# Attention scores from f32 queries and keys in place of f16 halves, in a fused transformer layer

**Trace summary.** How to read it: one execution, slowest core, us unless ns; L and a number is a source line. 1 busy time by engine, 2 the same in 40 slices (tenths; PEclk the granted TensorE clock), 3 DMA queues, 4 the chain that set the end, 5 groups by cost and what they waited for, 6 DMA issues and landing times.

```text
span 770.2 us, 13835 instructions
## 1 busy us (share of the span) xinstructions
PE 585.1 (76%) x4211; PEld 394.0 (51%) x4245; DVE 550.0 (71%) x945; ACT 483.8 (63%) x1223; POOL 380.5 (49%) x336
## 2 busy tenths in 40 slices
PE   4945998899897878898777777520799999999900
PEld 3423665566674655675445565320466666666600
DVE  5687988889989999888989877998233333333346
ACT  3758899899897877898777787743133333333321
POOL 1476568776566668577587541574022222222224
PEclk9969999999999999999999998855799999999965
DMA  9710020000100000200000054653111111111163
GB/s 328 231 46 0 2 56 1 1 1 1 43 7 2 1 29 28 56 2 1 0 29 29 1 169 160 205 186 109 33 53 49 53 54 49 54 52 50 41 200 127
DMA packets 35063, 48.93 MB, mean 64 GB/s; under 512 B 5310, under 2 KB 26176, under 8 KB 34753
## 3 DMA queue, kind: packets, MB, share of 16 engines
q1 hardware_dynamic: 31600, 39.85, 16.6%
q0 software_dynamic: 3408, 8.41, 3.1%
HBM read 32.63 MB, written 12.60 MB: 59 GB/s over the span
## 4 chain that ended last, share of the span: by engine, by line
DVE 30%; PE 30%; ACT 18%; issue 11%; DMA 4%; POOL 3%; SPq 3%; POOLq 0%; ACTq 0%; DVEq 0%
ACT exps L845 10%; DVE q_s L1125 5%; PE score L514 3%; DVE neg_max L1187 3%; DVE arot L1092 3%; PE o_ps L514 3%; PE o_ps L515 2%; PE o_ps L516 2%; PE t_ps L729 2%; PE score L515 2%; PE y L514 2%; PE score L516 2%; PE y L515 2%; PE y L516 2%; POOL routed L1364 2%
## 5 line engine op out<-in xcount | busy, mean ns | idle before, releaser
L1388 POOL TENSOR_TENSOR zrot<-zrot,sin_s 128x512 f32<-128x512 f32 x80 | 112.5, 1415 | 33.1 <-ACT zrot L822 33.1
L845 ACT ACTIVATE exps<-score,neg_max 128x128 f32<-128x128 f32 x256 | 90.5, 367 | 59.5 <-DVE neg_max L1187 59.2
L1427 POOL DMA_INDIRECT results<-q_s,hT x39 | 38.4, 985 | 161.0 <-ACT q_s L930 161.0
L1374 POOL TENSOR_TENSOR arot<-arot,zrot 128x512 f32<-128x512 f32 x65 | 86.3, 1328 | 53.9 <-DVE arot L1092 52.7
L1379 POOL TENSOR_TENSOR probs<-exps,inv_sum 128x256 f32<-128x256 f32 x64 | 61.0, 953 | 85.4 <-DVE inv_sum L1220 85.3
L514 PE MATMUL ring<-hT,region 128*128 128x512 f16 x160 | 64.0, 400 | 50.1 <-DVE arot L1092 45.2
L676 PE MATMUL y<-region,att 128*128 128x256 f16 x768 | 97.2, 278 | 0.7 <-DVE att L1211 0.7
L924 ACT ACTIVATE q_s<-t_ps 128x512 f16<-128x512 f32 x39 | 23.3, 597 | 103.6 <-PE t_ps L729 103.6
L676 PEld LDWEIGHTS y<-region,att 128*128 128x128 f16 x768 | 76.5, 100 | 11.3 <-DVE att L1211 0.9
L1315 DVE SCALAR_TENSOR_TENSOR q_s<-y,q_s 128x512 f32<-128x512 f32 x39 | 27.0, 691 | 61.7 <-PE y L516 61.7
L1300 DVE TENSOR_TENSOR q_s<-t_ps,q_s 128x512 f16<-128x512 f32 x39 | 27.0, 692 | 60.7 <-ACT q_s L924 60.7
(11 more groups left out here) (206 smaller groups left out, 1728.9 us busy)
## 6 DMA issues: line engine op xcount, KB each, us to landing
hT<-routed SPq DMA_DIRECT2D x39, 128.5 KB, 2.0
region<-results SPq DMA_DIRECT2D x16, 256.0 KB, 5.8
region<-region SPq DMA_DIRECT2D x12, 256.0 KB, 4.3
stage<-in_w SPq DMA_DIRECT2D x6, 512.0 KB, 5.5
hT<-in_w SPq DMA_DIRECT2D x6, 512.0 KB, 5.3
arot<-in_w SPq DMA_DIRECT2D x6, 512.0 KB, 4.0
q_s<-in_w SPq DMA_DIRECT2D x6, 512.0 KB, 5.2
x_s<-in_x SPq DMA_DIRECT2D x4, 512.0 KB, 7.1
```

The costliest lines, as they stand in the source:

```text
L845: last = A(exps[:, k % 2, j, :], score[k % 2][:, j * P:(j + 1) * P], ACT.Exp, bias=neg_max[:, k % 2, j:j + 1], accum_out=row_sum[:, k % 2, ...
L1374: Q.tensor_tensor(a, a, zrot[:, r % NZ, :], ALU.add).then_inc(s_rotated_pool, 1)
L1388: Q.tensor_tensor(z, z, sin_s[:, half * 512:(half + 1) * 512], ALU.mult).then_inc(s_turned, 1)
```

**Old kernel.**

| | before |
|---|---|
| time, median of 3 runs | 771.56 us (770.37 to 771.95) |
| profiled execution, its own time | 772.06 us |
| its span | 770.2 us |
| busy: TensorE, VectorE, ScalarE, GpSimd | 585.1, 550.0, 483.8, 380.5 us |
| chain that ended last, by engine | VectorE 30%, TensorE 30%, ScalarE 18%, issue 11% |
| chain, largest lines | ScalarE exps L845 10%, VectorE q_s L1125 5% |

**Task.**

```python
q = (x @ Wq + bq).reshape(b, s, NQ, HD).transpose(0, 2, 1, 3)
k = (x @ Wk + bk).reshape(b, s, NKV, HD).transpose(0, 2, 1, 3)
...
q = _rope(q)
k = _rope(k)
...
scores = jnp.einsum('bhqd,bhkd->bhqk', q, k) / np.sqrt(HD)
...
scores = jnp.where(allowed[None, None], scores, -jnp.inf)
weights = jax.nn.softmax(scores, axis=-1)
```

**Modification.** The rotation's sum is written, in f32, straight to the place from which the scores read, and no halves are made of it. The f32 tensors take the bytes that the two halves took. A unit's scores are four f32 matmuls instead of twelve f16 ones; TensorE waits for the sums themselves, and the engine that makes the sum waits until the scores that read the old content are done. Only the normalized input ("ln") is still split.

```diff
-SPLIT = [e for e in ORDER if e[0] in ("q", "k", "ln")]
-NSPLIT = len(SPLIT)
+SPLIT = [e for e in ORDER if e[0] == "ln"]
+IN_AROT = [e for e in ORDER if e[0] in ("q", "k", "ln")]
...
-        keys = carve(NKV * 2 * KEYS).rearrange("p (g s n) -> p g s n", g=NKV, s=2)
+        keys = carve(NKV * 2 * KEYS).bitcast(f32).rearrange("p (g n) -> p g n", g=NKV)
...
-        q_s = sb("q_s", [P, 2, 2, TILES, HG, 64], f16)
+        q_s = sb("q_s", [P, 2, TILES, HG, 64], f32)
...
+        def sum_of(e):
 
             kind, i, j = e
+            parts = product(e), zrot[:, ROPED_AT[e] % NZ, :]
             if kind == "q":
+                return (q_s[:, i // 4 % 2, :, i % 4, :], *(v.rearrange("p (t q) -> p t q", q=64) for v in parts))
+            return (keys[:, j, WINDOW + 512 * (i % 2):WINDOW + 512 * (i % 2 + 1)], *parts)
+
+        def free_for_sum(e):
+
+            kind, i, j = e
+            if kind == "q":
+                return (s_mod_wide, 4) if i < 8 else (s_scored, i // 4 * 4 - 4)
+            last_use = PER_HALF * (i - 1) + HALF * j if i % 2 == 0 else PER_HALF * (i - 2) + HALF * j + 3
+            return (s_scored, last_use + 1) if i >= 2 else (s_pool_ready, POOL_READY - 1)
...
                 if k % 4 == 0:
-                    need = max(SPLIT_AT[("q", k + 3, 0)], SPLIT_AT[("k", h, g)])
-                    pe.wait_ge(s_split_lo, need + 1)
+                    pool_sums, vector_sums = all_rotated(max(("q", k + 3, 0), ("k", h, g), key=NTH.get))
+                    pe.wait_ge(s_rotated_pool, pool_sums)
+                    if vector_sums:
+                        pe.wait_ge(s_rotated, vector_sums)
...
-                        mm(cols, qq(0), kk(0), start=False, stop=False)
-                        mm(cols, qq(0), kk(1), start=False, stop=False)
-                        last = mm(cols, qq(1), kk(0), start=False, stop=(blk == 1 and hp == 1))
...
+                        qq = q_s[:, k // 4 % 2, 2 * (t % HALF) + blk, 2 * hp:2 * hp + 2, :].rearrange("p h q -> p (h q)")
+                        last = mm(cols, qq, kk, start=False, stop=(blk == 1 and hp == 1))
...
-                        if e[0] == "ln":
-                            act.wait_ge(s_ring_freed, NTH[e] + 1)
-                        else:
-                            turned_sum, value = rotated(e)
-                            act.wait_ge(turned_sum, value)
...
-                        dst, src = dest(e, 0)
-                        A(dst, src, ACT.Copy).then_inc(s_split_hi, 1)
+                        act.wait_ge(s_ring_freed, NTH[e] + 1)
+                        A(normed_at(e, 0), product(e), ACT.Copy).then_inc(s_split_hi, 1)
...
             def low(e):
                 dve.wait_ge(s_split_hi, SPLIT_AT[e] + 1)
-                (hi, src), (lo, _) = dest(e, 0), dest(e, 1)
-                V.tensor_tensor(lo, src, hi, ALU.subtract).then_inc(s_split_lo, 1)
+                V.tensor_tensor(normed_at(e, 1), product(e), normed_at(e, 0), ALU.subtract).then_inc(s_split_lo, 1)
...
-                        a, r = arot[:, SPLIT_AT[e] % NA, :], ROPED_AT[e]
-                        pool.wait_ge(s_turned, r + 1)
+                        pool.wait_ge(s_turned, ROPED_AT[e] + 1)
                         pool.wait_ge(s_ring_freed, NTH[e] + 1)
-                        Q.tensor_tensor(a, a, zrot[:, r % NZ, :], ALU.add).then_inc(s_rotated_pool, 1)
+                        before, value = free_for_sum(e)
+                        pool.wait_ge(before, value)
+                        to, a, z = sum_of(e)
+                        Q.tensor_tensor(to, a, z, ALU.add).then_inc(s_rotated_pool, 1)
```

More of the change, by code:

```diff
@@ L214, in layer_kernel @@
             "p (a n) -> p a n", a=4)
-        q_flat = q_s[:, :, :, :, :, :].rearrange("p a s t h q -> p (a s t h q)")
+        q_flat = q_s[:, :, :, :, :].rearrange("p a t h q -> p (a t h q)").bitcast(f16)
         xT = q_flat[:, 0:1024].rearrange("p (a n) -> p a n", a=2)
@@ L378, in layer_kernel @@
         SPLIT_AT = {e: n for n, e in enumerate(SPLIT)}
+        AROT_AT = {e: n for n, e in enumerate(IN_AROT)}
         ROPED_AT = {e: n for n, e in enumerate(ROPED)}
@@ L392, in bias_of, with all_rotated, arot_free, product @@
             return (i % PER_HALF) // HALF * HG + i % HG if kind == "q" else NQ + j
-        def dest(e, s):
+        def all_rotated(e):
+            upto = [o for o in ROPED if NTH[o] <= NTH[e]]
+            return sum(o in ON_POOL for o in upto), sum(o in ON_VECTOR for o in upto)
+        def arot_free(e):
+            before = IN_AROT[AROT_AT[e] - NA]
+            return (s_split_lo, SPLIT_AT[before] + 1) if before in SPLIT_AT else rotated(before)
+        def product(e):
+            return arot[:, AROT_AT[e] % NA, :]
+        def normed_at(e, s):
+            _, i, j = e
+            return hT[:, s, j, 512 * (i % 2):512 * (i % 2 + 1)]
+        def sum_of(e):
             kind, i, j = e
-            src = arot[:, SPLIT_AT[e] % NA, :]
+            parts = product(e), zrot[:, ROPED_AT[e] % NZ, :]
             if kind == "q":
[L399 to L402, removed]
+                return (q_s[:, i // 4 % 2, :, i % 4, :], *(v.rearrange("p (t q) -> p t q", q=64) for v in parts))
[6 more added lines that the diff above has]
+            return (s_scored, last_use + 1) if i >= 2 else (s_pool_ready, POOL_READY - 1)
         @block.sync
@@ L458, in load_expert @@
                 elif n == 4:
-                    sp.wait_ge(s_split_lo, NSPLIT)
+                    sp.wait_ge(s_rotated, len(ON_VECTOR))
+                    sp.wait_ge(s_rotated_pool, len(ON_POOL))
                 elif n == 6:
@@ L618, in scores @@
                         cols = bank[:, (2 * blk + hp) * P:(2 * blk + hp + 1) * P]
[L620 to L630, removed]
-                        mm(cols, qq(0), kk(0), start=False, stop=False)
-                        mm(cols, qq(0), kk(1), start=False, stop=False)
-                        last = mm(cols, qq(1), kk(0), start=False, stop=(blk == 1 and hp == 1))
+                        if blk:
+                            kk = keys[:, g, WINDOW + t * P:WINDOW + (t + 1) * P]
+                        else:
+                            v = keys[:, g, 0:P]
+                            kk = bass.AP(v.tensor, v.offset + WINDOW + t * P,
+                                         [list(v.ap[0]), [-WINDOW, 2], [1, WINDOW]])
+                        qq = q_s[:, k // 4 % 2, 2 * (t % HALF) + blk, 2 * hp:2 * hp + 2, :].rearrange("p h q -> p (h q)")
+                        last = mm(cols, qq, kk, start=False, stop=(blk == 1 and hp == 1))
                 last.then_inc(s_scored, 1)
@@ L1085, in take @@
                 bank = ring[n % 2]
-                if e in SPLIT_AT and SPLIT_AT[e] >= NA:
-                    dve.wait_ge(s_split_lo, SPLIT_AT[e] - NA + 1)
+                if AROT_AT.get(e, 0) >= NA:
+                    before, value = arot_free(e)
+                    dve.wait_ge(before, value)
                 if kind in "kq":
@@ L1091, in take @@
                     dve.wait_ge(s_swapped, ROPED_AT[e] + 1)
-                    last = S_(arot[:, SPLIT_AT[e] % NA, :], bank[:, :], bias_c[:, col:col + 1],
+                    last = S_(product(e), bank[:, :], bias_c[:, col:col + 1],
                               cos_s[:, half * 512:(half + 1) * 512], ALU.add, ALU.mult)
@@ L1101, in take @@
                     if kind == "ln":
-                        last = V.tensor_scalar(arot[:, SPLIT_AT[e] % NA, :], bank[:, :],
+                        last = V.tensor_scalar(product(e), bank[:, :],
                                                mod_c[:, 2 + j, i // 2:i // 2 + 1], mod_c[:, j, i // 2:i // 2 + 1],
@@ L1116, in rotate @@
             def rotate(e):
-                r, a = ROPED_AT[e], arot[:, SPLIT_AT[e] % NA, :]
-                dve.wait_ge(s_turned, r + 1)
+                dve.wait_ge(s_turned, ROPED_AT[e] + 1)
                 dve.wait_ge(s_ring_freed, NTH[e] + 1)
-                V.tensor_tensor(a, a, zrot[:, r % NZ, :], ALU.add).then_inc(s_rotated, 1)
+                before, value = free_for_sum(e)
+                dve.wait_ge(before, value)
+                to, a, z = sum_of(e)
+                V.tensor_tensor(to, a, z, ALU.add).then_inc(s_rotated, 1)
             def low(e):
                 dve.wait_ge(s_split_hi, SPLIT_AT[e] + 1)
-                (hi, src), (lo, _) = dest(e, 0), dest(e, 1)
-                V.tensor_tensor(lo, src, hi, ALU.subtract).then_inc(s_split_lo, 1)
+                V.tensor_tensor(normed_at(e, 1), product(e), normed_at(e, 0), ALU.subtract).then_inc(s_split_lo, 1)
             def residual(h, q):
@@ L1343, in _ @@
             Q.memset(chosen[:, HALF, :], 0.0).then_inc(s_pool_ready, 1)
-            Q.memset(keys[:, :, :, 0:WINDOW], 0.0).then_inc(s_pool_ready, 1)
+            Q.memset(keys[:, :, 0:WINDOW], 0.0).then_inc(s_pool_ready, 1)
             Q.memset(pad[:, :], 0.0).then_inc(s_pool_ready, 1)
```

**Estimate beforehand.** VectorE was taken to bound the attention stage, TensorE after the change. 0.6 us saved over 57 units is 34 us, plus some 2 us in the start-up: 771.6 - 36, about 735 us, 8 times in 10 between 717 and 755.

**After the run.** Change in run time: -5.3%.

| | before | changed |
|---|---|---|
| median of 4 runs | 771.75 us (770.37 to 772.27) | 730.74 us (728.66 to 731.65) |
| ratio to before | | 0.9467, 95% interval 0.9443 to 0.9492 |
| profiled span | 770.2 us | 728.4 us |
| busy: TensorE, VectorE, ScalarE, GpSimd | 585.1, 550.0, 483.8, 380.5 us | 586.3, 475.3, 442.1, 360.2 us |

A forecast was written before the change was run, and what follows sets the result against it.

The forecast's parts named there:

- the main mechanism: Attention stage: removing low halves takes 77.6 us, 1.36 us a unit, off VectorE, which bounds the stage.
- VectorE bounded the loop: Attention stage before the change: VectorE busy 346 of 388 us, 6.07 us a unit, with ScalarE and TensorE close behind.
- forecast need of 4.7 us a unit: Attention stage after the change: VectorE falls from 6.07 to about 4.7 us a unit, ScalarE from 5.79 to 5.2.
- GpSimd would keep its time: Attention stage: the rotation's sum only writes to another place, so GpSimd keeps its 4.56 us a unit.
- f32 scores cost TensorE about 0.26 us a unit, with their weight loads hidden: Scores of a unit: eight f32 records take 0.93 us against about 0.67 for twelve f16 matmuls, 0.26 more.
- The case of unhidden loads: Scores: eight weight loads of 0.19 us not hidden put TensorE at 7.4 us a unit, about 806 us; slower given 0.05.
- TensorE's busy time would rise by as much: Attention stage: TensorE's need rises by 0.26, from 5.66 to 5.9 us a unit, the real need somewhat lower.
- TensorE would become the bound: Attention stage after the change: TensorE needs 5.9 us a unit, above ScalarE's 5.2 and VectorE's 4.7.
- The unit's time: Attention stage: a unit falls from 6.8 to about 6.2 us, 0.6 saved over 57 units, 34 us.
- the start-up would gain 2 us: Start-up: the first scores no longer wait for the splits, saving some 2 us.

**Why the prediction was right in its direction and its size, and which of its steps missed.**

The forecast was 735 us from 771.6; measured were 730.7 from 771.75. The gain was forecast as 36 us and measured as 41.0; the main mechanism was right, and several steps of the sum missed in opposite directions, so that the size is in part luck.

**The main cause.** The change took 80 subtractions off VectorE, the fullest engine of the attention loop, and that queue is in order, so everything behind them moved up. With only the subtractions put back, nothing waiting for them, the kernel took 767.6 us: 36.9 of the 41.0 us. With only ScalarE's 80 copies put back it took 740.9 us, 10.2 us more than the changed kernel. With both put back it took 772.8 us, a ratio of 1.0008 [0.9994, 1.0022] to the kernel before: the two loads are the whole gain. Put back singly they cost 47 us in sum, together 42, so 5 us of the two costs overlap. With memsets of about the same length in place of the subtractions the kernel took 759.9 us, 29.1 of the 36.9 us: most of what a subtraction costs is the time that it takes in VectorE's queue.

**That VectorE bounded the loop** was right: it was busy in 369.5 of 423.1 us, and TensorE waited 40.1 us for it to empty ring banks, 10.7 after the change. Its forecast need of 4.7 us a unit (a query tile and one key group) came out, 298.3 us over 63 steps; ScalarE's came to 5.05 us where 5.2 was forecast.

**That GpSimd would keep its time** was wrong, though nothing in the sum hung on it: with the same instructions it was busy 252.2 us in the loop and not 271.1, because VectorE's subtractions no longer ran beside it (271.4 us with the subtractions put back, 249.5 with memsets instead).

**That f32 scores cost TensorE about 0.26 us a unit, with their weight loads hidden,** was nearly right. The weight loads of the f32 scores last 194 ns each and lie behind the matmuls: eight records follow each other at 0.111 us and take 1.05 us in all, where twelve f16 ones took 0.83 us, 0.22 us more. The forecast's 0.116 us a record was a block's whole length through its number of records, which takes in the end of the last one. It was also read from the router's matmuls, which move 8 columns where the scores move 128: that both come to about 0.11 us is luck. The case of unhidden loads, 806 us, did not arise. An f32 matmul of 128 columns takes two records of 0.111 us, where an f16 one takes 0.055; that is four times. The Trainium skill, FP8 and Floating Point Precision, section TensorE Precision Notes, says that true FP32 makes 4 passes through the array, and the trace agrees.

**That TensorE's busy time would rise by as much** was wrong: it went from 347.2 to 349.1 us in the loop, and not up by the 14 that 0.22 us make over 63 steps. The 14 us are there when VectorE's subtractions and ScalarE's copies are put back beside the f32 scores: 361.2 us, at the clock of before (0.97). Without that work 12 us fall away again. The granted clock rose from 0.97 to 0.99, and a 512-column projection matmul lasts 383 ns instead of 395 on average. An estimate from stretches of 2 us (busy time times the missing share of the clock) puts 10 us of the loop's busy time before and 4 us after to the lower clock (1.2 GHz), about half of the 12. That the rest goes with fewer waits, and so fewer ends of bursts to count, is argued only. This step made the forecast a little too slow.

**That TensorE would become the bound** was half right. It is 92% busy after the change and leads the chain of waits with 51%. But with the scores cut to one f16 pass, less exact, TensorE lost 30.8 us in the loop and the loop only 11.4; the kernel took 716.5 us. TensorE holds the loop after the change only in part; that the softmax's chain through VectorE and ScalarE holds the rest is argued, not shown.

**The unit's time** was the term that was mis-sized: 6.2 us was forecast, 0.6 saved; measured are 381.0 / 63 = 6.05 us, 0.67 saved, 42.1 us in the loop instead of 34. Two of its parts missed in opposite directions. TensorE's need came to 349.1 / 63 = 5.54 us and not 5.9, and what the loop takes beyond that need, put at 0.3 us without a row, came to 0.5. The saving was also counted only for the 57 units that pass between 72 and 460 us, where the loop has 63 steps: 0.6 us over 63 would have been 38.

**That the start-up would gain 2 us** was wrong; it lost 0.7. The wait for the split that the 2 us stood for was 0.55 us long. The sum now goes straight into the bytes of the queries, which still hold the modulation's weights at that time, so GpSimd waits for those matmuls where ScalarE had to before. GpSimd's timeline, first of the changed kernel and then of the kernel before:

```profile
36.89 1.27 POOL L1386 TENSOR_TENSOR q_s<-arot,zrot 128x512 f32<-128x512 f32 x1 [1.96 <-PE y L560]
...
46.45 2.00 POOL L1361 TENSOR_TENSOR rstd<-var_eps,power 128x4 f32<-128x4 f32 x1
```

```profile
45.39 1.02 POOL L1351 TENSOR_TENSOR rstd<-var_eps,power 128x4 f32<-128x4 f32 x1
```

The reciprocal square root of the next half's norm (rstd) stands in the same queue. It ended at 48.45 us, where before it ended at 45.39 + 1.02 = 46.41: it began 1.06 us later and lasted 0.98 us longer. The norm, and the transposes that TensorE takes ahead of the first scores, wait for it. TensorE's timeline, first of the changed kernel and then of the kernel before:

```profile
52.84 1.09 PE L575 MATMUL ring<-ident_f,stage 128*128 128x128 f32 x4 [6.84 <-DVE stage L1073]
54.15 1.91 PE L656 MATMUL score<-region,q_s 128*128 128x128 f32 x8 [0.22 <-issue]
```

```profile
52.28 1.09 PE L548 MATMUL ring<-ident_f,stage 128*128 128x128 f32 x4 [4.60 <-DVE stage L1065]
53.92 0.31 PE L631 MATMUL score<-region,q_s 128*128 128x128 f16 x1 [0.55 <-DVE q_s L1125]
...
55.10 0.31 PE L633 MATMUL score<-region,q_s 128*128 128x128 f16 x1
```

The wait for the split is gone as forecast, but the norm ahead of it came later, so the first scores start 0.23 us later than before. They take 1.91 us, where the twelve f16 matmuls took 55.10 + 0.31 - 53.92 = 1.49. The granted clock was 0.50 in both stretches, the lower of TensorE's two clocks (1.2 GHz); TensorE had waited 6.84 us ahead of the transposes, and 4.60 before. The 0.23 and 0.42 us make up the 0.7. That the later begin of the square root comes from GpSimd's new wait is read from the order of its queue, not from a run, and why it lasted longer stays open.

**What to carry to other kernels.**

In a pipeline of in-order engines, price an operation by the engine whose queue it stands in. Put back into the changed kernel, 80 subtractions, 72 us of VectorE's loop time, cost 36.9 us and 80 copies, 38 us of ScalarE's, 10.2 us, while 14 us more of matmuls on TensorE did not show as long as VectorE was full. Once VectorE was relieved TensorE's time counted in part: 30.8 us off it took 11.4 us off the loop. Take the gain only as far as the next engine: here it was TensorE, from 82% to 92% busy. When a product is written straight to its final place, look at what lies in those bytes at the time, because the wait for it moves to the engine that writes.

**What the runs showed of the hardware.**

A VectorE operation with two inputs in SBUF and a GpSimd one that reads SBUF hold each other up. The 80 subtractions that were put back took 1048 ns on average, where the shortest took 659, and GpSimd's sine products beside them took 1436 ns instead of 1313; with memsets of about the same total on VectorE (87.0 us against 83.8) they took 1336, and every memset 272 ns. The Trainium skill, SBUF — State Buffer, section Who interferes with whom, says that a VectorE instruction with two SBUF inputs contends with a GpSimd instruction that reads SBUF, and one with at most one input, outside certain modes, does not; the traces agree. Removing such an operation so gave GpSimd 19 us of the loop back, though none of its work was taken away. In the kernel's time, about the same time of VectorE's cost 36.9 us with the reads and 29.1 us without them.
